# Attention scratch in stack order, two large reads, shift rows ahead of x, and three bank pairs for the first maxima

## The diff under test

Scratch is laid out as the stacks are: half, row, head, token. Each term is written once for each row group that holds it, so a half of it is one DMA with one to three copies (12 write DMAs for 7), and both halves are read with one DMA each for q and k over 112 partitions (2 reads for 12). Rows 48 to 63 of half 0 in scratch are filled with ones once. q and k channels are ordered by halves of the heads. The first pair's reads are cut in two by sequence. The shift of sequence 1 is issued ahead of the load of x, with one semaphore for each half. The first maxima of all rotate over three pairs of PSUM banks.

```diff
-RUNS = ((0, 0, 2), (1, 1, 1), (2, 1, 0))
-PARTS_DMA = 16 * 7
+Q_SLOTS = (slice(0, 3), slice(3, 6, 2), slice(4, 5))
+K_SLOTS = (slice(2, 5), slice(0, 6, 5), slice(1, 2))
+PARTS_DMA = 16 * 12
+READ = HALF + DATA
...
-        q_dram = nc.dram_tensor("q_scratch", [3, D, H, TOK], BF16).ap()
-        k_dram = nc.dram_tensor("k_scratch", [4, D, H, TOK], BF16).ap()
+        q_dram = nc.dram_tensor("q_scratch", [2, HALF, HS, TOK], BF16).ap()
+        k_dram = nc.dram_tensor("k_scratch", [2, HALF, HS, TOK], BF16).ap()
...
-            sp.wait_ge(pool_consts, 2)
+            sp.wait_ge(pool_consts, 3)
+            for dram in (q_dram, k_dram):
+                sp.dma_start(dram[0, DATA:HALF].rearrange("r h t -> (r h) t"), fill[:, :]).then_inc(rows_filled, 16)
...
-                for row, qn, kn in RUNS:
-                    for hf in range(2):
-                        rows = slice(HALF * hf + row, HALF * hf + DATA, len(RUNS))
-                        heads = slice(HS * hf, HS * hf + HS)
-                        sp.dma_start(q_stack[buf][rows, :, :], q_dram[qn:qn + 2, :, heads, :].rearrange("n d h t -> (n d) h t")).then_inc(stack_in, 16)
-                        sp.dma_start(k_stack[buf][rows, :, :], k_dram[kn:kn + 2, :, heads, :].rearrange("n d h t -> (n d) h t")).then_inc(stack_in, 16)
+                for stacks, dram in ((q_stack, q_dram), (k_stack, k_dram)):
+                    sp.dma_start(stacks[buf][0:READ, :, toks],
+                                 dram.rearrange("f r h t -> (f r) h t")[0:READ, :, toks]).then_inc(done, 16)
...
-                    for at in [at for at, kept in enumerate((2, 0, 1)) if kept == n]:
-                        sp.dma_start(q_dram[at], q_parts[:, n, :]).then_inc(parts_out, 16)
...
+                    for m, (dram, parts, slots) in enumerate(((q_dram, q_parts, Q_SLOTS), (k_dram, k_parts, K_SLOTS))):
+                        sp.wait_ge(sem_of, 2 * p + m + 1)
+                        copies = len(range(*slots[n].indices(TERMS)))
+                        for hf in range(2):
+                            rows = dram[hf, 0:DATA].rearrange("(s d) h t -> s d h t", d=D)[slots[n]]
+                            sp.dma_start(rows.rearrange("s d h t -> (d h) s t"),
+                                         parts[HALF * hf:HALF * hf + HALF, n:n + 1, :].to_broadcast([HALF, copies, TOK])).then_inc(parts_out, 16)
...
                     stack(p + 1, 1 - buf)
+                shift(p, buf, 1)
                 if loads:
                     load_x(p + 2)
-                shift(p, buf, 1)
...
             front(0)
-            stack(0, 0)
+            sp.wait_ge(rows_filled, 32)
+            stack(0, 0, slice(0, T))
+            stack(0, 0, slice(T, TOK), done=late_in)
...
-                        pe.wait_ge(max_done, NMP * p + NMAX * b + u)
+                    elif u >= len(banks):
+                        pe.wait_ge(max_done, NMP * p + NMAX * b + u - len(banks) + 1)
...
-            maxima(0, 0, 0, 0, NMAX)
+            maxima(0, 0, 0, 0, NMAX, banks=first_max)
```

More of the change, by code:

```diff
@@ L108, in constants @@
     ang = np.arange(H, dtype=np.float32)[:, None] * theta[None, :].astype(np.float32)
-    cos = np.repeat(np.cos(ang), 2, axis=1).T.reshape(-1)
-    sin = (np.repeat(np.sin(ang), 2, axis=1) * np.tile([-1.0, 1.0], D // 2)).T.reshape(-1)
+    cos = np.repeat(np.cos(ang), 2, axis=1).reshape(2, HS, D).swapaxes(1, 2).reshape(-1)
+    sin = (np.repeat(np.sin(ang), 2, axis=1) * np.tile([-1.0, 1.0], D // 2)).reshape(2, HS, D).swapaxes(1, 2).reshape(-1)
     c[:, C_COS:C_COS + 2 * C] = np.tile(cos, 2)
@@ L174, in layer_program @@
         k_parts = sb("k_parts", [P, 3, TOK], BF16)
+        fill = sb("fill", [P, TOK], BF16)
         q_rest = sb("q_rest", [P, TOK])
@@ L212, in layer_program @@
         acc = sb("acc", [P, TT, C])
-        score_ps = [bank("score0", [P, 512]), bank("score1", [P, 512])]
-        up_ps = [bank("up0", [P, 512]), bank("up1", [P, 512])]
+        score_ps = bank("score", [P, 2, 512])
+        up_ps = bank("up", [P, 2, 512])
         max_ps = bank("max", [P, 2, 512])
+        first_max = [max_ps, score_ps, up_ps]
+        score_ps = [score_ps[:, 0, :], score_ps[:, 1, :]]
+        up_ps = [up_ps[:, 0, :], up_ps[:, 1, :]]
         att = bank("att", [P, 512])
@@ L259, in layer_program @@
         parts_out = sem("parts_out")
+        rows_filled = sem("rows_filled")
         stack_in = sem("stack_in")
+        late_in = sem("late_in")
         v_out = sem("v_out")
@@ L269, in layer_program @@
         maxT_ready = sem("maxT_ready")
-        shift_in = [sem(f"shift_in{b}") for b in range(2)]
+        shift_in = [[sem(f"shift_in{b}{hf}") for hf in range(2)] for b in range(2)]
         scores = sem("scores")
@@ L307, in layer_program @@
         NC_DMA, NWA_DMA, NW_DMA = 1, 2, 9
-        STACK_DMA = 16 * 12
+        STACK_DMA = 16 * 2
         x_pairs = x.rearrange("(n s) (t p) c -> n p (s t) c", s=2, p=P)
@@ L353, in _, with stack @@
             sp.dma_start(b2_sb[:, :], b2).then_inc(loaded_w, 16)
-            def stack(p, buf):
+            def stack(p, buf, toks=slice(0, TOK), done=stack_in):
                 sp.wait_ge(parts_out, PARTS_DMA * p + PARTS_DMA)
                 if p < 2:
-                    sp.wait_ge(stack_ones, 2 * p + 2)
+                    sp.wait_ge(stack_ones, p + 1)
                 reuse(sp, scores, NSP * (p - 1))
-                for row, qn, kn in RUNS:
-                    for hf in range(2):
-                        rows = slice(HALF * hf + row, HALF * hf + DATA, len(RUNS))
-                        heads = slice(HS * hf, HS * hf + HS)
-                        sp.dma_start(q_stack[buf][rows, :, :], q_dram[qn:qn + 2, :, heads, :].rearrange("n d h t -> (n d) h t")).then_inc(stack_in, 16)
-                        sp.dma_start(k_stack[buf][rows, :, :], k_dram[kn:kn + 2, :, heads, :].rearrange("n d h t -> (n d) h t")).then_inc(stack_in, 16)
+                for stacks, dram in ((q_stack, q_dram), (k_stack, k_dram)):
+                    sp.dma_start(stacks[buf][0:READ, :, toks],
+                                 dram.rearrange("f r h t -> (f r) h t")[0:READ, :, toks]).then_inc(done, 16)
             def values(p, buf):
@@ L381, in front @@
                     sem_of = (qk_first, qk_second, qk_third)[n]
-                    sp.wait_ge(sem_of, 2 * p + 1)
-                    for at in [at for at, kept in enumerate((2, 0, 1)) if kept == n]:
-                        sp.dma_start(q_dram[at], q_parts[:, n, :]).then_inc(parts_out, 16)
-                    sp.wait_ge(sem_of, 2 * p + 2)
-                    for at in [at for at, kept in enumerate((0, 1, 0, 2)) if kept == n]:
-                        sp.dma_start(k_dram[at], k_parts[:, n, :]).then_inc(parts_out, 16)
+                    for m, (dram, parts, slots) in enumerate(((q_dram, q_parts, Q_SLOTS), (k_dram, k_parts, K_SLOTS))):
[5 more added lines that the diff above has]
+                                         parts[HALF * hf:HALF * hf + HALF, n:n + 1, :].to_broadcast([HALF, copies, TOK])).then_inc(parts_out, 16)
                 sp.wait_ge(v_ready, p + 1)
@@ L396, in shift @@
                     sp.dma_start(q_stack[buf][at:at + 3, :, b * T:b * T + T].rearrange("n (hp i) t -> n hp i t", i=2),
-                                 maxT[3 * HPH * hf:3 * HPH * hf + 3 * HPH, :, b * T:b * T + T]).then_inc(shift_in[b], 16)
+                                 maxT[3 * HPH * hf:3 * HPH * hf + 3 * HPH, :, b * T:b * T + T]).then_inc(shift_in[b][hf], 16)
             def store(p):
@@ L428, in _ @@
         def _(pool):
+            two_ones = float(np.array([0x3F803F80], np.uint32).view(np.float32)[0])
             pool.memset(wg_f[:, :], 0.0).then_inc(pool_consts, 1)
             pool.memset(bg_row[:, :], BIG).then_inc(pool_consts, 1)
+            pool.memset(fill[:, :].bitcast(F32), two_ones).then_inc(pool_consts, 1)
             pool.memset(neg_half[:, :], -0.5).then_inc(pool_consts, 1)
             pool.memset(eps[:, :], EPS).then_inc(pool_consts, 1)
-            pool.wait_ge(pool_consts, 4)
+            pool.wait_ge(pool_consts, 5)
             def inverse_root(var, mom_sem, eps_out, var_sem, root, root_sem, p):
@@ L488, in ones_and_zeros @@
             def ones_and_zeros(n):
-                for hf in range(2):
-                    pool.memset(k_stack[n][HALF * hf + KB:HALF * hf + HALF, :, :].bitcast(F32), two_ones).then_inc(stack_ones, 1)
-                pool.wait_ge(stack_ones, 2 * n + 2)
+                pool.memset(k_stack[n][HALF + KB:P, :, :].bitcast(F32), two_ones).then_inc(stack_ones, 1)
+                pool.wait_ge(stack_ones, n + 1)
                 pool.memset(v_diag[n][:, :, :, :], 0.0).then_inc(v_zero, 1)
                 pool.wait_ge(v_zero, n + 1)
-            two_ones = float(np.array([0x3F803F80], np.uint32).view(np.float32)[0])
             pool.wait_ge(x_rstd, 1)
@@ L537, in max_rows @@
                 act.wait_ge(maxT_ps, 2 * p + b + 1)
-                reuse(act, shift_in[b], 32 * p)
+                for hf in range(2):
```

(36 more changed lines are left out.)

## What the kernel has to compute

```python
xn = layernorm(x)
q, k, v = split(xn @ W_attn + b_attn, 3)
q, k = rotate(q), rotate(k)               # [B, 16, 256, 8], angle by head index
att = softmax(where(causal, q @ k.T / sqrt(8), -inf))
x = x + (att @ v) @ W_proj + b_proj
h = layernorm(x)
w, idx = top_k(h @ Wg + bg, 2)            # 6 experts, 2 taken
combine = sum(one_hot(idx) * softmax(w))
x = x + sum_e combine[e] * (gelu(h @ W1[e] + b1[e]) @ W2[e] + b2[e])
```

## The kernel as it stood

| | before |
|---|---|
| median of the runs | 566.68 us |
| profiled execution, its own time | 572.51 us |
| its span | 570.7 us |
| PE busy | 439.2 us (77%) |
| DVE busy | 345.4 us (61%) |
| ACT busy | 248.4 us (44%) |
| POOL busy | 198.3 us (35%) |
| mean granted TensorE clock | 0.865 |
| DMA queue q1 | 44808 packets, 31.14 MB, 24.9% of 16 engines |
| chain that ended last | PE 31%, issue 20%, DVE 18%, POOL 13%, SPq 6%, DMA 6%, ACT 5% |

### One profiled run, no edit

The page is one execution under the profiler, slowest core; times in us unless marked ns, Lnnn a source line. Parts: engine busy times, 40 slices in busy tenths (PEclk is TensorE's granted clock), DMA queues, the critical chain, the costliest instruction groups (busy, mean ns, idle before and its releaser), DMA issues.

```text
span 570.7 us, 17830 instructions
## 1 busy us (share of the span) xinstructions
PE 439.2 (77%) x7391; PEld 304.9 (53%) x7391; DVE 345.4 (61%) x895; ACT 248.4 (44%) x385; POOL 198.3 (35%) x205
## 2 busy tenths in 40 slices
PE   2224748598689879887988978886988798799887
PEld 1112424246466556645664746654664566476676
DVE  6335615575368826894589637882689457836633
ACT  1202212235535546443645644553645373447261
POOL 4602416243063325352263307332535244320000
PEclk9755755559789989999899979997999998879989
DMA  6650370006300460027101640047002800000000
GB/s 188 159 72 3 102 132 2 4 24 163 50 3 21 121 115 3 7 72 163 17 4 47 154 53 3 22 123 111 2 13 77 147 6 4 20 5 2 20 1 19
DMA packets 44879, 32.20 MB, mean 56 GB/s; under 512 B 20085, under 2 KB 43144, under 8 KB 43272
## 3 DMA queue, kind: packets, MB, share of 16 engines
q1 hardware_dynamic: 44808, 31.14, 24.9%
HBM read 19.20 MB, written 11.53 MB: 54 GB/s over the span
## 4 chain that ended last, share of the span: by engine, by line
PE 31%; issue 20%; DVE 18%; POOL 13%; SPq 6%; DMA 6%; ACT 5%; DVEq 0%; POOLq 0%; ACTq 0%
POOL p_sum L471 11%; PE down L1105 10%; PE up L1093 6%; DVE neg_max L713 4%; DVE xn L678 3%; SPq L365 3%; SPq L366 3%; DMA q_stack<-maxT 2%; PE att L1044 2%; DMA k_scratch<-k_parts 2%; ACT probs L551 2%; DVE acc L824 2%; PE max L975 1%; PE score L1009 1%; PE att L1027 1%
## 5 line engine op out<-in xcount | busy, mean ns | idle before, releaser
L471 POOL TENSOR_TENSOR p_sum<-p_sum,probs 128x256 f32<-128x256 f32 (+2 forms) x120 | 107.9, 900 | 106.3 <-ACT probs L551 95.5
L713 DVE TENSOR_REDUCE neg_max<-max 128x4 f32<-128x1024 f32 (+2 forms) x96 | 100.1, 1043 | 65.4 <-PE max L975 65.4
L551 ACT ACTIVATE probs<-score 128x512 f32<-128x512 f32 (+1 forms) x160 | 83.1, 550 | 114.8 <-PE score L1009 110.9
L1105 PE MATMUL down<-w_sb,hidden 128*128 128x128 f32 x720 | 95.6, 288 | 3.0 <-ACT hidden L557 3.0
L1105 PEld LDWEIGHTS down<-w_sb,hidden 128*128 128x128 f32 x720 | 87.8, 199 | 12.8 <-ACT hidden L557 7.9
L824 DVE SCALAR_TENSOR_TENSOR acc<-down,combine,acc 128x128 f32<-128x128 f32 x180 | 50.6, 343 | 50.8 <-PE down L1105 50.7
L557 ACT ACTIVATE hidden<-up,b_col 128x512 f32<-128x512 f32 x87 | 57.6, 687 | 49.9 <-PE up L1093 49.6
L471 POOL TENSOR_TENSOR p_sum<-probs 128x896 f32<-128x896 f32 x15 | 31.4, 2097 | 125.6 <-ACT probs L551 125.6
L1027 PE MATMUL att<-probs,v_diag 128*32 128x256 f32 (+7 forms) x1024 | 60.7, 326 | 3.6 <-ACT probs L551 2.1
L1003 PE MATMUL score<-mask_k,ident_b 64*32 64x64 bf16 (+1 forms) x1280 | 32.5, 196 | 37.7 <-DMA q_stack<-maxT 36.9
L1009 PE MATMUL score<-q_stack,k_stack 51*32 51x160 bf16 (+7 forms) x2048 | 54.6, 243 | 0.3 <-issue 0.3
(11 more groups left out here) (135 smaller groups left out, 641.8 us busy)
## 6 DMA issues: line engine op xcount, KB each, us to landing
q_stack<-q_scratch SPq DMA_DIRECT2D x48, 128.0 KB
k_stack<-k_scratch SPq DMA_DIRECT2D x48, 128.0 KB
k_scratch<-k_parts SPq DMA_DIRECT2D x32, 128.0 KB, 1.8
q_scratch<-q_parts SPq DMA_DIRECT2D x24, 128.0 KB, 1.8
xs<-L_attn_x SPq DMA_DIRECT2D x8, 256.0 KB, 4.8
v_scratch<-v_tok SPq DMA_DIRECT2D x8, 256.0 KB, 2.4
v_diag<-v_scratch SPq DMA_DIRECT2D x32, 64.0 KB, 2.9
layer_out<-acc SPq DMA_DIRECT2D x8, 256.0 KB, 2.3
```

The source lines that it names most:

```text
L471: pool.tensor_tensor(total, sofar, new, ALU.add).then_inc(key_sums, 1)
L551: nc.scalar.activation(probs_of(u, 1)[:, 0, :], score_ps[n % 2][:, 0:UNIT_COLS[u]], ACT.Exp, scale=SCALE).then_inc(exps, 1)
L713: nc.vector.tensor_reduce(neg_max[:, b * NQ + qt, :].rearrange("p (f m) -> p f m", f=2)[:, :, hp:hp + n], max_ps[:, :, 0:n * keys].rearran ...
L1105: last = mm(banks[e % len(banks)][:, t * C:t * C + C], hidden[:, (e * CH + c) % HIDS, t * P:t * P + P], w2_sb[:, e * CH + c, :], start=(c ...
```

## Forecast, written ahead of the run

Where the change acts, the kernel was taken to wait for a chain through SyncE and the DMA queue, not engine throughput. 566.7 - 8.5 - 17 is about 541, taken as 543 us as later engines give some back; range 530 to 557.

## Measured

Faster: a run takes 3.3% less time than it did.

The changed kernel took 551.66 us (median of four, 550.14 to 552.0), the kernel before 568.53 us on the same occasions. The ratio is 0.9667, with a 95% interval of 0.9628 to 0.9706: 3.3% faster. The profiled execution took 550.14 us and its span is 548.3 us.

What follows compares the result with a forecast made beforehand.

Steps and rivals of the forecast that it cites:

- The start: Kernel start: reads that end earlier and faster first maxima together gain 8 to 9 us.
- The reads were to begin 1 us later and end 5 us earlier: Kernel start: longer writes delay the first reads by about 1 us, yet they end some 5 us earlier.
- Three bank pairs: Kernel start: six matmul-then-reduce rounds take 12 us and, with three PSUM bank pairs, nearer 8.
- 2 to 3 us for each of the seven steps: Loop steps with a next pair: shift rows issued at once shorten each by 2 to 3 us, 17 us in all.
- The queueing: Loop steps: the shift, though issued at once, queues behind the large reads, so 2 to 3 us are counted per step.
- the 1.84 MB take 6 to 9.5 us: Stack reads of a pair: by estimate their 1.84 MB take 6 to 9.5 us.
- the half that the first maxima need: Kernel start: half of the 1.84 MB, all that the first maxima need, takes 3 to 5 us.
- the ten saved issues: SyncE, each pair: ten of twelve read issues go away, about 6.3 us of SyncE.
- The other side, 578 us: Extra writes delay reads 2 us, full queues land the shift 1 to 2 us later seven times: 578 us; slower 0.06.
- The added bytes: DMA traffic per pair: writes go from 0.92 to 1.57 MB, reads from 1.57 to 1.84 MB.

## Looking back

### Why the prediction was nearly right, and what in it was not

The main cause is a shorter wait of TensorE. The kernel works on one pair of sequences after the other, and the scores of a pair's second sequence wait for its shift rows, the row maxima that a small DMA of SyncE writes into `q_stack`. The change brings these rows in less time: in the step of pair 3 it is 5.25 us in place of 6.76 from the end of the ScalarE copy that makes them ready to the first score matmul that waits for them. Over the span TensorE waits 24.8 us for shift rows in place of 36.9. These 12.1 us are the largest part of the 22.4 us by which the two traces differ; 7.2 us come at the start, and 4.1 us are less busy time of TensorE for the same matmuls in the seven steps that have a next pair, while other idle time there grew by 1.7 us.

The step of pair 3 in all the kernels that ran, in us, with the wait for shift rows over the whole span:

| kernel | shift issued after ready | ready to use | score's wait | granted clock | step | wait over the span | ratio to before |
|---|---|---|---|---|---|---|---|
| before | 3.7 | 6.8 | 3.7 | 0.94 | 61.4 | 36.9 | 1 |
| before, shift ahead of x alone | 2.7 | 5.8 | 2.8 | 1.00 | 58.9 | 27.6 | 0.986 |
| changed, x ahead of the shift | 0.0 | 6.4 | 3.4 | 0.94 | 61.6 | 30.9 | 0.9938 |
| changed | 0.0 | 5.25 | 2.2 | 1.00 | 58.4 | 24.8 | 0.9667 |
| changed, first maxima in one bank pair | 0.0 | 5.2 | 2.2 | 0.97 | 59.2 | 25.0 | 0.9774 |
| changed, shift ahead of the reads | 0.0 | no wait | 0 | 1.00 | 58.0 | 4.1 | 0.9748 |
| changed, 14 reads of spread partitions | 5.3 | 7.7 | 4.6 | 0.95 | 62.7 | 43.5 | 1.0074 |
| changed, 14 reads of neighbouring partitions | 3.1 | 13.5 | 10.4 | 0.90 | 68.3 | 81.5 | 1.0776 |

Point by point:

- **The outcome.** 543 us were forecast, with 530 to 557 as the range; 551.66 was measured, against 568.53 before. The gain was forecast at 24 us and is 17 by the medians. In the two traces it is 22.4, as that of the kernel before lies 4.0 us above its median and that of the changed one 1.5 below; the terms of the forecast are compared with the traces below, so they look nearer than they were.
- **The start, forecast at 8 to 9 us: 7.2 us.** The shift rows of the first sequence are issued at 40.25 in place of 47.46 us. The sum was near, its terms were not. The reads were to begin 1 us later and end 5 us earlier: they begin 3.6 us later (24.76 after 21.19), behind twelve write issues of 0.57 to 0.71 us, and the one that the chain shows lands 2.6 us earlier (31.29 after 33.93). Three bank pairs were to bring 4 us; with the first maxima put back in one pair the six reductions take 10.35 us in place of 5.8, which is 4.5.
- **"2 to 3 us for each of the seven steps" with a next pair: the mean of 2.1 us hides a spread.** Between the issues of successive shifts of sequence 0, the seven steps gain 0.7, 4.8, 3.0, 3.0, 1.9, 1.0 and 0.2 us, 14.5 of the 17 forecast. In the first step, the rows are issued at 65.85, half a microsecond behind 1.84 MB of reads, and land 8.7 us later; the score waits 7.5 us, as it did before the change. The queueing was named in the forecast, but given one mean price for all steps. The forecast also let the 1.84 MB take 6 to 9.5 us, from a stretch at 188 GB/s (which alone gives 9.8); a large k read landed 10.1 us after its issue in the median, and the half that the first maxima need took 5.8 us, not 3 to 5.
- **The order of the shift and the load of x had no price of its own, and is the larger of the two parts of the change that were put back alone.** The forecast gave the ten saved issues 6.3 us of SyncE and no price to x, 0.26 MB that SyncE loads for a later pair. Putting x back ahead in the changed kernel took it to 0.9938 of before, 2.7% of the time lost, against 1.1% with the first maxima back in one bank pair; the order alone in the kernel before brought 1.4%. The parts do not add up: the rest without the order is worth 0.6%, the order alone 1.4%, both 3.3%. Why is not shown. The separate semaphore for each half of the shift rows and the cut of the first pair's reads were not run by themselves.
- **The count of reads matters as well, and it was right to count it.** The same bytes by fourteen reads a pair, each of 16 partitions that lie 7 apart, took 1.0074 of before, 4.1% of the time more than the changed kernel: SyncE needs 9.7 us to issue them, and the shift leaves 5.3 us late. The twelve reads of before were not run in the new layout.
- **The clock was left out.** It has a part, and a smaller one than the wait. In the steps of pairs 2 to 6 of the kernels with two or twelve reads a pair, TensorE was busy for 49.8 to 50.6 us where the granted clock was 1.00, 51.0 to 51.5 at 0.97 and 51.5 to 53.2 at 0.94, for the same matmuls. After the change the clock is higher in the steps of pairs 1 to 4, and TensorE is busy for 8 us less there; in those of pairs 0, 5 and 6 it is busy for 3.9 us more. With x put back ahead of the shift in the changed kernel, TensorE is busy for 7.6 us longer in all and waits 6.1 us longer, so there the busy time is the larger part. What makes the clock fall is not settled. In four of the five loop steps of the kernel before it fell while TensorE waited for shift rows, as here in that of pair 3, but in that of pair 6 it stayed up through a wait of 3.4 us (the granted clock is the last number but two; 0.50 is 1.2 GHz):

```profile
262.00:269.00 7.00, 5.26 (x109) 4.51 (x107) 2.85 (x12) 2.21 (x6) 4.18 (x5) 1.00 0.68 152
270.00:276.00 6.00, 4.95 (x74) 2.69 (x78) 0.53 (x2) 3.63 (x5) 0.00 (x0) 0.50 0.29 48
...
452.00:460.00 8.00, 3.89 (x84) 2.31 (x83) 2.90 (x6) 3.52 (x5) 0.72 (x2) 1.00 0.40 59
```

  The Trainium skill, in "TensorE: Matmul & The Clock Gate", on HAM oscillation, describes such a pattern, a DMA wait in every turn of a loop after which the next turn starts with the slow clock; this trace agrees in those four loop steps and not in the fifth. The length of the wait for shift rows does not decide it: with x ahead of the shift the clock fell at a wait of 2.1 us (pair 2), with one bank pair at one of 1.2 us (pair 2), in the changed kernel during or about 1 us after waits of 3.1, 2.5 and 2.1 us (pairs 4 to 6), and with the order alone in the kernel before it held through one of 2.75 us (pair 3). So that the shorter wait is what raised the clock is argued and not shown.
- **The other side, 578 us, did not come.** It had the shift land 1 to 2 us later than before. In the step of pair 3 it is in use 1.5 us sooner after it is ready, and in no step later than before by over 0.1 us. The added bytes are paid for, though: with the shift rows issued ahead of the large reads, its wait shrinks to 4.1 us in all, the next pair's maxima wait instead, 38.9 us in all (14.7 of them at the start, where the changed kernel has 13.2), and the time is 0.9748 of before, no better than the changed kernel's.

### What to carry to other kernels

Where a small transfer is waited for and a large one is not, look at what the issuing engine and the queue have in front of it, and price both: the issues (0.6 us each for most here) and the bytes. A quarter of a megabyte in front cost 2.7% of the time (15 us), more than its own 1.1 us in each of six steps: in the traces TensorE was also busy for 7.6 us longer with the same matmuls, at a mean granted clock of 0.872 in place of 0.893. When a wait is moved off one consumer, check who is next to wait for the same bytes.

### What the runs showed of the hardware

Reads of 16 neighbouring partitions each were slower than reads of 16 partitions that lie 7 apart. Here is the step of pair 3 of the kernel with fourteen reads of neighbouring partitions, then that of the kernel with fourteen spread reads: queue, packets, megabytes, share of 16 engines. All DMAs of the step are in it.

```profile
q1 hardware_dynamic: 5980, 4.51, 40.6%
```

```profile
q1 hardware_dynamic: 5980, 4.51, 26.8%
```

For the same packets and bytes the engines were busy for 40.6% of 68.3 us in the first, 27.7 us, and for 26.8% of 62.7 us in the second, 16.8 us; from the issue of the shift rows to their use it took 10.4 us against 2.3. By the kernels' times it is 614.4 us against 576.3. The Trainium skill, in "SBUF — State Buffer", on the DMA port swizzle, says that bandwidth goes by how many of the 16 ports the partitions reach, and that partitions 0 to 15 reach four; the measurement agrees in direction, though no run here tells ports from other reasons. The issue itself went the other way: in the median a read held SyncE for 0.42 us with neighbouring partitions and for 0.59 us with spread ones.
